# Negated row maxima written into the score banks by ScalarE instead of added by a TensorE product

### What is the reference?

```python
scale = QK_DIM ** (-0.5)
...
scores = jnp.einsum('bhqd,bhkd->bhqk', q, k) * scale
causal = jnp.tril(jnp.ones((S, S), dtype=bool))
scores = jnp.where(causal, scores, jnp.finfo(scores.dtype).min)
attn = jax.nn.softmax(scores, axis=-1)
out = jnp.einsum('bhqk,bhkd->bhqd', attn, v)
```

### What does the change do?

From group 1 on, the units of query tiles 4 to 7 have no shift product. For each of these tiles one product of all ones and the diagonals goes to a side bank (piece "n"), and ScalarE copies it back over the diagonals in `shift`: every partition then holds the negated maxima. Before each unit ScalarE copies this tile into the score bank (`seed`), and the score products accumulate onto it. The wide maxima of groups 1 to 4 are placed at other steps. In group 2 a wait of the first value product is for an earlier piece.

```diff
+SEEDED = (4, 5, 6, 7)
...
+def seeded(g, qt):
+
+    return g > 0 and qt in SEEDED
+
+
+def on_vector(u):
+
+    return False
+
+
+def seeds(n, diagonal):
+
+    found = [m for m in range(n + 1) if seeded(m // NU, UNITS[m % NU][0]) and on_vector(m % NU) == diagonal]
+    return len(found)
...
-    wide_then = (0, 0, 1, 1, 2, 2, 3, 3,  4, 5, 5, 6, 6, 7, 8, 8,
-                 9, 10, 10, 11, 11, 12, 13, 13,  14, 15, 16, 17, 18, 19, 20, 21)
+    wide_then = (0, 0, 0, 1, 1, 1, 2, 2,  3, 3, 4, 4, 5, 6, 6, 7,
+                 8, 8, 9, 10, 10, 11, 12, 12,  13, 14, 14, 15, 17, 17, 18, 20)
...
+        if g > 0:
+            for qt, at in zip(SEEDED, (5, 10, 15, 23)):
+                put(g * NU + at, "n", g, qt)
...
+TAKEN_BY_ACT = ("a", "v", "gate", "mod2", "n")
...
+                elif kind == "n":
+                    dst, src = shift[:, i, :, :], b.rearrange("p (h n) -> p h n", h=HG)
...
+            def seed(n):
+
+                g, u = divmod(n, NU)
+                qt, kt = UNITS[u]
+                act.wait_ge(exp_done, n + 1)
+                if kt == 0:
+                    act.wait_ge(side_taken, act_pieces(SEQ["n", g, qt]))
+                nc.scalar.activation(score_bank(u), shift[:, qt, :, :], ACT.Copy).then_inc(seeded_act, 1)
...
+                g, u = divmod(s + 2 * LAG, NU)
+                if 0 < g < NG and seeded(g, UNITS[u][0]) and not on_vector(u):
+                    seed(s + 2 * LAG)
...
+                elif kind == "n":
+                    pe.wait_ge(shift_done, shifts_up_to(g, i))
+                    last = nc.tensor.matmul(b, ones_r[:, :], shift[:, i, :, :], start=True, stop=True)
...
+                elif seeded(g, qt):
+                    pe.wait_ge(seeded_act, seeds(n, False))
                 else:
                     pe.wait_ge(exp_done, n + 1)
...
-                nc.tensor.matmul(b, k_hi[:, keys], hi[:, :, part], start=True, stop=False)
-                nc.tensor.matmul(b, k_hi[:, keys], lo[:, :, part], start=False, stop=False)
-                nc.tensor.matmul(b, k_lo[:, keys], hi[:, :, part], start=False, stop=False)
-                last = nc.tensor.matmul(b, ones_r[:, :], shift[:, qt, :, :], start=False, stop=(kt < qt))
-                if kt == qt:
+                nc.tensor.matmul(b, k_hi[:, keys], hi[:, :, part], start=not seeded(g, qt), stop=False,
+                                 skip_group_check=seeded(g, qt))
+                nc.tensor.matmul(b, k_hi[:, keys], lo[:, :, part], start=False, stop=False,
+                                 skip_group_check=seeded(g, qt))
+                masked = kt == qt
+                last = nc.tensor.matmul(b, k_lo[:, keys], hi[:, :, part], start=False,
+                                        stop=seeded(g, qt) and not masked, skip_group_check=seeded(g, qt))
+                if not seeded(g, qt):
+                    last = nc.tensor.matmul(b, ones_r[:, :], shift[:, qt, :, :], start=False, stop=not masked)
+                if masked:
...
-                    pe.wait_ge(side_taken, act_pieces(len(ORDER) - 1))
+                    pe.wait_ge(side_taken, act_piece("v", 7))
```

More of the change, by code:

```diff
@@ L135 @@
 SEQ = {piece[1:]: n for n, piece in enumerate(ORDER)}
-TAKEN_BY_ACT = ("a", "v", "gate", "mod2")
+TAKEN_BY_ACT = ("a", "v", "gate", "mod2", "n")
 def dve_pieces(seq):
@@ L146, in act_pieces, with shifts_up_to @@
     return sum(p[1] in TAKEN_BY_ACT for p in ORDER[:seq + 1])
+def shifts_up_to(g, qt):
+    seq = SEQ["m", g, maxima_of(qt)[-1]]
+    return sum(tile_end(p[1], p[3]) for p in ORDER[:seq + 1])
 def act_piece(kind, i):
@@ L343, in build @@
         score_ready = sem("score_ready")
+        seeded_act = sem("seeded_act")
         exp_done = sem("exp_done")
@@ L650, in make_shift, with take @@
                 last.then_inc(shift_done, 1)
-            def take(kind, i):
-                seq = SEQ[kind, 0, i]
+            def take(kind, g, i):
+                seq = SEQ[kind, g, i]
                 b = side_bank(seq)
@@ L695, in _ @@
                     elif kind in TAKEN_BY_ACT:
-                        take(kind, i)
+                        take(kind, g, i)
                 if s == START + HG - 1:
@@ L926, in scores @@
                     pe.wait_ge(k_lo_ready, qt * P // CH + 1)
-                if kt == 0:
-                    pe.wait_ge(shift_done, g * NT + qt + 1)
+                if kt == 0 and not seeded(g, qt):
+                    pe.wait_ge(shift_done, shifts_up_to(g, qt))
                 keys, part = slice(kt * P, (kt + 1) * P), slice(qt * P, (qt + 1) * P)
                 hi, lo = q_hi[g % 2], q_lo[g % 2]
-                nc.tensor.matmul(b, k_hi[:, keys], hi[:, :, part], start=True, stop=False)
-                nc.tensor.matmul(b, k_hi[:, keys], lo[:, :, part], start=False, stop=False)
-                nc.tensor.matmul(b, k_lo[:, keys], hi[:, :, part], start=False, stop=False)
-                last = nc.tensor.matmul(b, ones_r[:, :], shift[:, qt, :, :], start=False, stop=(kt < qt))
-                if kt == qt:
+                nc.tensor.matmul(b, k_hi[:, keys], hi[:, :, part], start=not seeded(g, qt), stop=False,
[8 more added lines that the diff above has]
+                if masked:
                     last = nc.tensor.matmul(b, ident_bf[:, :], mask_kq[:, :].unsqueeze(1).broadcast_to([P, HG, P]),
-                                            start=False, stop=True)
+                                            start=False, stop=True, skip_group_check=seeded(g, qt))
                 last.then_inc(score_ready, 1)
```

### What does the profiler show before the change?

One profiled execution on the slowest core, in us unless ns is written; L12 is line 12 of the kernel. 1 busy time (PEld: TensorE's weight loads), 2 busy tenths in 40 slices (PEclk: granted clock), 3 DMA queues, 4 the chain that ended last, 5 costly groups with the idle time before them and its releaser, 6 DMA issues.

```text
span 437.7 us, 9547 instructions
## 1 busy us (share of the span) xinstructions
PE 398.2 (91%) x3546; PEld 298.9 (68%) x3546; DVE 352.8 (81%) x816; ACT 237.3 (54%) x515; POOL 191.3 (44%) x156
## 2 busy tenths in 40 slices
PE   2987998999999999999999999999999999999713
PEld 2865875767777777777677777767776777777501
DVE  4577786878797898977888996898997788885677
ACT  1345444567785675766575767476767233343150
POOL 2256134046774599755275616266528011111202
PEclk9998999999999999999999999999999999999955
DMA  8960000000000000000000000000000200000002
GB/s 263 262 223 1 1 0 2 1 2 0 2 2 1 1 0 3 1 1 1 1 2 1 1 2 2 1 1 2 1 1 1 97 2 1 1 0 2 1 0 96
DMA packets 6463, 10.85 MB, mean 25 GB/s; under 512 B 657, under 2 KB 4338, under 8 KB 6418
## 3 DMA queue, kind: packets, MB, share of 16 engines
q1 hardware_dynamic: 5986, 9.66, 7.3%
q10 hardware_dynamic: 432, 0.59, 0.4%
HBM read 9.20 MB, written 1.05 MB: 23 GB/s over the span
## 4 chain that ended last, share of the span: by engine, by line
PE 75%; DVE 12%; issue 6%; ACT 4%; DMA 1%; POOL 1%; ACTq 0%; DVEq 0%; POOLq 0%
PE ps L959 10%; PE ps L836 10%; PE ps L931 9%; PE ps L934 8%; PE ps L932 8%; PE ps L933 8%; PE ps L847 4%; PE ps L969 4%; PE ps L815 2%; PE ps L936 2%; PE ps L817 2%; PE ps L816 2%; DVE rec L1258 2%; DVE row_part L1189 2%; DMA wmod<-in_wmod_dram 1%
## 5 line engine op out<-in xcount | busy, mean ns | idle before, releaser
L679 ACT ACTIVATE probs<-ps 128x512 f32<-128x512 f32 x180 | 106.7, 595 | 150.1 <-PE ps L934 111.2
L480 POOL TENSOR_TENSOR swapped<-swapped,tab_sin 64x512 f32<-64x512 f32 x32 | 41.7, 1304 | 112.0 <-ACT swapped L633 111.8
L1186 DVE CUSTOM_DVE_ANT_0 ps<-ps,mask 128x128 f32<-128x128 f32 (+3 forms) x160 | 77.8, 495 | 13.7 <-PE ps L836 12.5
L836 PE MATMUL ps<-k_hi,q_hi 128*128 128x512 f32 (+2 forms) x240 | 81.9, 391 | 3.4 <-ACT swapped L633 1.6
L931 PE MATMUL ps<-q_hi,k_hi 128*128 128x512 f32 x180 | 77.6, 431 | 0.0
L934 PE MATMUL ps<-shift,ones_r 128*128 128x512 f32 x180 | 71.3, 396 | 0.0
L933 PE MATMUL ps<-q_hi,k_lo 128*128 128x512 f32 x180 | 71.1, 395 | 0.0
L932 PE MATMUL ps<-q_lo,k_hi 128*128 128x512 f32 x180 | 71.1, 395 | 0.0
L1250 DVE TENSOR_TENSOR added<-added,probs 128x512 f32<-128x512 f32 x70 | 68.9, 985 | 1.1 <-DVE added L1250 0.5
L483 POOL TENSOR_TENSOR q_full<-q_full,swapped 64x512 f32<-64x512 f32 x40 | 57.0, 1426 | 28.2 <-DVE swapped L1156 20.3
L1258 DVE RECIPROCAL rec<-ps 128x128 f32<-128x128 f32 x40 | 38.2, 956 | 27.6 <-PE ps L969 27.1
(11 more groups left out here) (164 smaller groups left out, 537.9 us busy)
## 6 DMA issues: line engine op xcount, KB each, us to landing
wqT<-in_wqT_dram SPq DMA_DIRECT2D x5, 288.0 KB, 11.9
x<-in_x_dram SPq DMA_DIRECT2D x2, 512.0 KB, 5.5
x<-in_x_dram SPq DMA_DIRECT2D x1, 1024.0 KB, 5.2
out_dram<-oT SPq DMA_DIRECT2D x4, 256.0 KB, 2.3
wkT<-in_wkT_dram SPq DMA_DIRECT2D x5, 192.0 KB, 12.2
wo<-in_wo_dram SPq DMA_DIRECT2D x1, 640.0 KB, 16.3
wmod<-in_wmod_dram ACTq DMA_DIRECT2D x1, 512.0 KB, 6.5
wgate<-in_wgate_dram SPq DMA_DIRECT2D x1, 512.0 KB, 14.4
```

Source lines behind the costliest of these rows:

```text
L679: nc.scalar.activation(probs[:, u % NP_, :], score_bank(u), ACT.Exp, scale=SCALE).then_inc(exp_done, 1)
L836: return nc.tensor.matmul(b[:, 0:wide], q_hi[g % 2][:, j, qt * P:(qt + 1) * P], k_hi[:, k0:k0 + wide], start=True, stop=True)
L1186: last = V.tensor_tensor_reduce(b[:, 0:w], b[:, 0:w], mask[:, CH - w:], 1.0, LOWEST, ALU.add, ALU.max, accum_out=dst)
```

### What were the times without the change?

| | before |
|---|---|
| time, median of 3 | 440.88 us (440.65 to 444.09) |
| profiled execution: time, span | 439.51 us, 437.7 us |
| TensorE busy (products) | 398.2 us, 91% of the span |
| VectorE busy | 352.8 us, 81% |
| ScalarE busy | 237.3 us, 54% |
| GpSimd busy | 191.3 us, 44% |
| chain that ended last | PE 75%, DVE 12%, issue 6%, ACT 4% |
| shift product (L934) on that chain | 8% |

### Faster or slower?

New time over old: 1.059, so slower.

The changed kernel took 467.01 us (median of 4 runs, 464.48 to 469.19) against 440.76 us before: 1.059 times as long, 95% interval 1.049 to 1.069. It is 26 us slower where 9.5 us faster was forecast.

What follows compares the result with a forecast made beforehand. TensorE was taken to set the pace in groups 1 to 4. Gains of 1.5 us in each of groups 1 to 3 (4.5 us) and 5 us in group 4 summed to 9.5 us, giving 431.5 us, range 425 to 440.

Steps and rivals of the forecast that it cites:

- TensorE sets the pace, and a shift product is worth 0.235 us on the path: Groups 1 to 4: TensorE busy for all but about one us of 66 to 72; dropping 104 shift products saves 24.4 us.
- The 16 spreading products put 3.8 us back: Groups 1 to 4: products spreading the maximum over the rows cost TensorE 3.8 us, leaving 20.6 us less, 5.2 a group.
- ScalarE has room: 64 us of work in 72: Groups 1 to 3: seeds and copies raise ScalarE from about 46 of 72 us to 64, 17.9 us more a group.
- The seeds stand late in an ordered queue, and 1.5 us a group stay as gain: Groups 1 to 3: seeds queue behind other ScalarE work, TensorE waits in heavy steps; gain 1.5 us each instead of 5.2.
- In group 4 it all fits, and nearly 5 us are gained: Group 4: ScalarE has only 23 us of work in 66, so the added copies fit and nearly 5 us are gained.
- The strongest way to the other side: seeds late in nearly every heavy step, 8 us in each of groups 1 to 3, 444 us: Groups 1 to 3: about 24 late seeds a group cost 8 us against 5.2 saved; chance of slower by over 1%: 0.09.

### Why was the prediction wrong?

The main cause of the 26 us is that both new kinds of work put ScalarE between two pieces of TensorE's ordered work, and TensorE waits there for more than it was relieved of. The new work is of two kinds: seeds (ScalarE's copies of the negated maxima into the score bank, each ahead of a unit's first score product) and spreading pieces (a product of ones and the diagonals, and ScalarE's copy of it). The four pieces a group are enough for most of the loss: with them and the row-maximum products at their new steps, but without one seed, the kernel took 463.5 us against 443.5 us for the kernel before beside it. In the stretch of groups 1 to 4 that is 20.1 of the 24.7 us lost. The seeds lose by themselves too: alone they gave 455.8 us against 440.6 us, with 24.4 us of products gone from TensorE. In that stretch the moved maxima alone cost 6.5 us, the pieces alone (a step later than in the change, behind the maxima of before) 19.9 us, the seeds alone 13.7 us. The sum, 40 us, is more than the 24.7 us of all together, so the waits overlap, and how the 24.7 us are to be shared out depends on the order in which one adds the parts (steps 6.5, then pieces 13.6, then seeds 4.6).

- *TensorE sets the pace, and a shift product is worth 0.235 us on the path.* True of the kernel before. The 104 products did go: 3546 products became 3458, 104 less and 16 more. That this turns into time was the error: TensorE got 20.6 us less to do and, reckoned from the starts of its products, 44 us more idle time.
- *The 16 spreading products put 3.8 us back.* Here the sum failed first. The products do take that, but their price was 13.6 us on top of the moved maxima and 19.9 us alone. The forecast counted the piece as TensorE's work and did not ask what it waits for: row maxima, their reduction, four diagonals on ScalarE (1.3 us together), only then the product, then a copy of 0.59 us, then the scores. The shift product had used the same diagonals some steps later, without the copy. In the kernel with moved maxima and pieces but no seeds, TensorE stood still for 1.5 us at the longest of these products, and it started 0.14 us after ScalarE's last diagonal.
- *ScalarE has room: 64 us of work in 72.* The work in groups 1 to 3 was estimated about right (59.6 to 61.9 us were measured), but averaged over the wrong stretch. Seeds stand only in units 10 to 35 of a group (tiles 4 to 7), and there ScalarE went from 33.4 to 47.1 us of work, while TensorE needs about 42 us (47.2 us less 26 shift products of 0.235 us, and 3 spreading products more). Read from that stretch, which took 47.2 us before, the gain in groups 1 to 3 is zero at best. In place of 1.5 us gained a group, 6.6 to 9.2 us were lost. That ScalarE's time matters was shown with seeds cut to 32 columns: with the same order and the same number of instructions, the stretch of groups 1 to 4 became 14.7 us shorter (450.5 us in all), about 4 us of it by TensorE's clock. How much of the loss is load and how much the wait for a late seed is open: with the narrow seeds half of the added idle time ahead of the first score products stayed, 10 of 19.5 us.
- *The seeds stand late in an ordered queue, and 1.5 us a group stay as gain.* The mechanism was named, and it was mis-sized. The added idle time ahead of seeded scores is 5.3 to 5.6 us in each of groups 1 to 3 and 3 us in group 4. But the place in the queue is not the cure: with the seeds directly behind the exponential the kernel took 470.5 us, since the swaps (copies that free a side bank) and the diagonals then came late.
- *In group 4 it all fits, and nearly 5 us are gained.* Group 4 became 0.5 us longer instead of 5 us shorter, though ScalarE was busy for only 42.0 of 73.7 us. Load is not the explanation there, waits are: TensorE's idle time grew by 3 us ahead of scores and 1.4 us ahead of spreading products.
- *The row-maximum products moved to earlier steps* had no term in the sum. They alone cost 6.5 us in the stretch, by TensorE's waits for VectorE to free side banks.
- *The strongest way to the other side: seeds late in nearly every heavy step, 8 us in each of groups 1 to 3, 444 us.* The seeds alone added just that ahead of the first score products, 8 us in each of groups 1 to 3, but also 4 us in group 4, where none was counted. It left out the pieces and the maxima.

Not tried was the kernel with all parts and a third score bank, or with more steps between a tile's maxima and its piece; whether any arrangement of the change gains is open.

### What carries over to other kernels?

When work is moved to an engine that is not the bottleneck, add up that engine's work in the stretch where the moved work stands, not over the whole stage, and compare it with what is left for the bottleneck there. Price each new instruction of the bottleneck by the chain that must end before it, not by its own duration: a product of 0.24 us that stands in an ordered queue right behind another engine's result cost 0.85 to 1.2 us each (13.6 and 19.9 us for 16). Moving a late instruction forward in a full queue pushes others back: here the seeds directly behind the exponential made the kernel slower still (470.5 against 467.0 us), so ask who waits for what is pushed back.

### What did the runs show of the hardware?

TensorE's granted clock fell from 2.4 to 1.2 GHz (1.00 to 0.50 in the records) four times in groups 1 to 4 of the changed kernel, twice in group 2 and twice in group 3, for 3.4 us each. Before, it stayed at full speed there. One such stretch shows in the distance between products, 0.43 us in place of 0.235 us, right after a wait (L936 is a spreading product, L877 a row-maximum product, L977 to L982 are score products):

```profile
264.66 0.62 PE L936 MATMUL ps<-shift,ones_r 128*128 128x512 f32 x1 [0.81 <-ACT shift L676]
265.08 0.41 PE L877 MATMUL ps<-k_hi,q_hi 128*128 128x256 f32 x1
265.30 0.63 PE L977 MATMUL ps<-q_hi,k_hi 128*128 128x512 f32 x1
265.72 0.63 PE L979 MATMUL ps<-q_lo,k_hi 128*128 128x512 f32 x1
266.15 0.63 PE L982 MATMUL ps<-q_hi,k_lo 128*128 128x512 f32 x1
```

Units 10 to 35 hold the same work of TensorE and ScalarE in each of groups 1 to 3. At full clock (group 1) they took 50.9 us, and with two stretches at half clock 53.3 and 52.7 us (the clock is the figure behind the last busy time):

```profile
160.50:211.40 50.90, 43.84 (x409) 29.62 (x408) 41.20 (x89) 47.16 (x101) 38.60 (x30) 1.00 0.01 2
```

```profile
311.50:364.20 52.70, 46.36 (x409) 31.39 (x408) 40.54 (x89) 47.20 (x101) 26.71 (x20) 0.94 0.01 2
```

So the clock cost about 4 us in all. In groups 1 to 4 it fell in all three kernels with full seeds (four times in the changed kernel, once with the seeds alone, and four times with the seeds first, twice for 6.8 us), and in none without them, though TensorE waited there too, for up to 1.5 us at a product with the pieces and no seeds. So waiting alone does not bring the fall here; what it takes besides stays open. The Trainium skill, page "TensorE: Matmul & The Clock Gate", section "A second HAM failure mode: psum-queue depth-cycling", tells of a kernel whose short idle times between groups of products let the clock go down and up again. The trace of the changed kernel agrees in kind, with four falls among TensorE's waits and none in these groups before.

The Trainium skill, page "ScalarE: Activation LUTs", section "Step-by-step: what each stage is for", says that ScalarE writes to PSUM faster than to SBUF. The instruction's own time does not show it here: the seed, from SBUF to PSUM, took 601 ns at the median, and the copy of the spreading product, from PSUM to SBUF in the same shape, 592 ns. The two differ in what they read from as well, so they do not measure the destination alone.
